# GpSimd's queue in a decoder layer: the sum of a state into y, ahead of the split of the next query and key weights

## The chip, the cores and the metric

One NeuronCore of a Trainium2 chip runs the whole layer in one launch. The time is the device time of one execution in microseconds (us). GpSimd is the engine that the profile calls POOL, VectorE is DVE, ScalarE is ACT, TensorE is PE (PEld its weight loads), and SyncE (SP) issues the loads. Each engine works off a queue of its own in program order, and semaphores tie the queues together.

## The reference

A decoder layer on 4 sequences of 256 tokens and width 256, cut to what matters:

```python
x = layernorm(x + attn(x))                 # 16 heads of 128, causal
x = layernorm(x + ssm(ctx, z=x))           # 16 states, 256 channels
x = layernorm(x + moe(x))                  # 16 experts, top 4, and a shared one

# attention, a head
q, k, v = x @ W_Q.T, x @ W_K.T, x @ W_V.T
out += softmax(mask(q @ k.T / sqrt(128))) @ v @ W_O.T

# state space model, a state n
dA = exp(dt * A[n]); dBu = dt * u * B[n]
state = scan(state * dA + dBu)             # along the 256 tokens
y += state * C[n]                          # the sum into y
```

## The kernel before

TensorE multiplies in float32 by parts: each operand is split into a rounded part `hi` (type fp32r) and a rest `lo`, and three products are added. So every weight needs a split: `hi` is a copy, `lo` is raw minus hi.

The attention's 16 heads and the scans of the state space model run at the same time. TensorE works on the heads. VectorE and ScalarE drain its results, make the softmax, and in between do the scans: 16 states times 2 halves of the tokens make 32 steps, j = 0 to 31, two a head. A step j is:

- ScalarE: `da` (line 745), an exponential
- GpSimd: `dbu` (`make_dbu`, line 476), 128x1024, once the scan j-2 is done, since there are two buffers
- VectorE: the scan into `state` (line 1042), and the product of state and C into `stage` (`times_c`, line 1050), called `cstate` in the code, again with two buffers
- GpSimd: `add_y` (line 484) issues a DMA that adds `cstate` to `y`. It waits for the product of step j and until the sum of step j-1 has landed, since sums into the same y must not overlap:

```python
pool.wait_ge(cmul, j + 1)
pool.wait_ge(y_summed, 16 * j)
```

VectorE's product of step j needs the buffer that the sum of step j-2 reads.

Besides this GpSimd splits the weights: `wqk` (query and key, 128x512), `wv` (128x512) and `wo` (128x256), each out of a raw buffer that SyncE fills again once the split is done. In the loop ScalarE makes `wqk_hi` (line 801) and GpSimd only its lo (`lo_part`, line 625). From head 8 on GpSimd makes both (lines 444 and 446).

The heads go in pairs. Pair 0 stands ahead of a loop, pairs 1 to 3 are in a loop (`whole_head` on GpSimd; in the trace pair 1 is at 100 to 141 us, pair 2 at 141 to 182, pair 3 at 182 to 223), and pairs 4 to 7 (heads 8 to 15, up to about 400 us) are written out (`tail_head`). In a pair's first head a, GpSimd has the dbu of step 2a, the sum of step 2a-2, the splits of wqk, wo and wv, the dbu of step 2a+1 and the sum of step 2a-1. The second head has the same without wv. VectorE's order in a pair p of the loop, steps numbered by j = 4p, without the softmax's row reciprocals:

- first head: q_lo, pT_lo, k_lo, scan j-1, z_lo, masks, product j-1, scan j
- second head: q_lo, pT_lo, product j, k_lo, scan j+1, z_lo, masks, product j+1, scan j+2, product j+2, v_lo

After the attention the experts run until the end of the span, with no scan beside them.

Of the kernel before, what the change touches and what calls it, by code (L numbers as in the profile page):

```python
# [105 lines left out]
def decoder_layer(nc, ins, out):  # L106
    with ExitStack() as ctx:
# [318 lines left out]
        def _(pool):  # L426
# [46 lines left out]
            def make_dbu(s, half, loads, j):  # L473
                pool.wait_ge(bc_load[s], loads)
                pool.wait_ge(scanned, j + 1)
                pool.tensor_tensor(dbu[:, s % 2, :].rearrange("p (m t) -> p m t", t=CH),  # L476
                                   dtu[:, :, half * CH:(half + 1) * CH],
                                   b_all[:, s, :].unsqueeze(1).to_broadcast([P, DM, CH]), ALU.mult).then_inc(dbu_done, 1)

            def add_y(s, half, j):  # L480
                pool.wait_ge(cmul, j + 1)
                pool.wait_ge(y_summed, 16 * j)
                pool.nop(nofuse=True)
                pool.dma_start(y[:, half, :, :].rearrange("p m t -> p (m t)"), cstate[:, s % 2, :], accum_op=ALU.add)\  # L484
                    .then_inc(y_summed, 16)

            def split_wqk(k, slot):
                pool.wait_ge(ld_wqk, 16 * (k + 1))
                split(wqk_raw[:, :], wqk_hi[slot], wqk_lo[slot], wqk_h, wqk_s, k + 1 if k < 4 else k - 5)

            def split_wo(k, slot):
                pool.wait_ge(ld_wo, 16 * (k + 1))
                split(wo_raw[:, :], wo_hi[slot], wo_lo[slot], wo_h, wo_s, k + 1)

            def split_wv(k, slot):
                pool.wait_ge(ld_wv, 16 * (k + 1))
                split(wv_raw[:, :], wv_hi[slot], wv_lo[slot], wv_h, wv_s, k + 1)
# [19 lines left out]
            def past_q(p, i):  # L517
                pool.wait_ge(filled, PRE_UNITS + PAIR_UNITS * p + HALF_UNITS * i + 1)

            def past_turn(p, i):  # L520
                pool.wait_ge(filled, PRE_UNITS + PAIR_UNITS * p + HALF_UNITS * i + P_U + 1)

            def whole_head(p, i, first):
                a = 2 * p + i
                s = (2 * a) % 4 if first else 2 * i
                loads = 32 if first else 32 * (p + 1)
                if not first:
                    make_dbu(s, 0, loads, 2 * a)
                if first:
                    past_q(p, i)  # L530
                    split_wqk(a + 2, i)
                else:
                    lo_part(wqk_raw[:, :], wqk_hi[i], wqk_lo[i], wqk_act, wqk_s, a - 1)
                if not first:
                    add_y(s, 0, 2 * a - 2)
                past_turn(p, i)
                split_wo(a + 1, 1 - i)
                if i == 0:
                    split_wv(p + 1, 0)
                if not first:  # L540
                    make_dbu(s + 1, 0, loads, 2 * a + 1)
                    add_y(s + 1, 0, 2 * a - 1)

            def scan_parts(j):
                make_dbu(j % 4, j // STATES, 32 * (j // 4 + 1), j)

            def sum_part(j):
                add_y(j % 4, j // STATES, j)

            def tail_head(a):  # L550
                p, i = a // 2, a % 2
                scan_parts(2 * a)
                past_q(p, i)
                if a == 8:
                    split_wqk(10, WQ_SLOT[10])
                elif a in (9, 10):
                    split_wqk(2 * a - 6, WQ_SLOT[2 * a - 6])
                elif a == 13:
                    split_wqk(16, WQ_SLOT[16])
                sum_part(2 * a - 2)  # L560
                if a in (8, 10, 12):
                    k = {8: 5, 10: 7, 12: 8}[a]
                    split_wv(k, WV_SLOT[k])
                if a == 9:
                    split_wo(10, 2)
                elif a == 15:
                    past_turn_last()
                    split_down(0, True)
                    split_gate_up(2, True)
                    split_gate_up(3, True)  # L570
                else:
                    past_turn(p, i)
                    if a == 14:
                        norm_scale(1, 0)
                    if a == 8:
                        split_wo(9, 1)
                    elif a in (10, 11):
                        split_wo(2 * a - 8, WQ_SLOT[2 * a - 8])
                    elif a == 14:
                        split_wo(16, WQ_SLOT[16])  # L580
                if a == 9:
                    split_wv(6, WV_SLOT[6])
                elif a == 13:
                    norm_scale(0, 0)
                scan_parts(2 * a + 1)
                if a in (8, 9, 10):
                    split_wqk(2 * a - 5, WQ_SLOT[2 * a - 5])
                elif a == 13:
                    split_wqk(17, WQ_SLOT[17])
                elif a == 14:  # L590
                    split_gate_up(0, True)
                    split_gate_up(1, True)
                sum_part(2 * a - 1)
                if a in (9, 10, 11):
                    split_wo(2 * a - 7, WQ_SLOT[2 * a - 7])
                elif a == 14:
                    split_wo(17, WQ_SLOT[17])
                elif a == 15:
                    split_down(1, True)

            def past_turn_last():
                pool.wait_ge(filled, PRE_UNITS + PAIR_UNITS * (PAIRS - 1) + HALF_UNITS + 1)
# [4 lines left out]
            def split_gate_up(n, both):  # L607
                k, i = raw_of(n), slot_of(n)
                pool.wait_ge(ld_gu[k], raw_count(n))
                if both:  # L610
                    split(gu_raw[k], gu_hi[i], gu_lo[i], gu_h, gu_s, both_count(n))
                else:
                    lo_part(gu_raw[k], gu_hi[i], gu_lo[i], gu_act, gu_s, n - 3)

            def split_down(n, both):
                k, i = raw_of(n), slot_of(n)
                pool.wait_ge(ld_dn[k], raw_count(n))
                if both:
                    split(dn_raw[k], dn_hi[i], dn_lo[i], dn_h, dn_s, both_count(n))
                else:  # L620
                    lo_part(dn_raw[k], dn_hi[i], dn_lo[i], dn_act, dn_s, n - 3)

            def lo_part(raw, hi, lo, hi_sem, lo_sem, n):
                pool.wait_ge(hi_sem, n)
                pool.tensor_tensor(lo, raw, hi.bitcast(F32), ALU.subtract).then_inc(lo_sem, 1)

            def norm_scale(order, half):
                ts = slice(4 * half, 4 * half + 4)
                pool.wait_ge(ln_eps, order + 1)
                pool.tensor_tensor(rstd[:, ts], veps[:, ts], mhalf[:, ts], ALU.pow).then_inc(ln_rstd, 1)  # L630
# [11 lines left out]
            pool.memset(probs[:, :, EXPERTS:EXPERTS + 8], -1.0).then_inc(consts, 1)  # L642

            whole_head(0, 0, True)
            first_steps()
            whole_head(0, 1, True)
            pool.wait_ge(y_init, DM)
            for j in range(2):
                make_dbu(2 + j, 0, 32, 2 + j)
                add_y(j, 0, j)  # L650
            with pool.Fori(1, LOOPED) as p:
                for i in range(2):
                    whole_head(p, i, False)
            pool.wait_ge(acc_set, 1)
            for a in range(2 * LOOPED, HEADS):
                tail_head(a)
# [1002 lines left out]
```

## Time and profile before

| | |
|---|---|
| median of 3 runs | 662.27 us (658.09 to 663.87) |
| profiled execution | 660.94 us, its span 659.1 us |
| busy: PE, DVE, ACT, POOL | 89%, 65%, 57%, 64% of the span |
| mean granted TensorE clock | 0.953 of full speed |
| stage of the scans and heads 2 to 15 | about 100 to 400 us of the span |
| `y<-stage` sums | 32, 6.8 us from issue to landing in the median |

The span runs from the first to the last instruction, and 1.8 us of the execution lie around it. The shares are means over stages that differ: up to about 400 us three engines take turns at the same buffers, and after 432 us TensorE is busy nearly all the time.

### The profile page before, as it was taken

To read this page: it belongs to the slowest core of one execution; us is meant where nothing else is said; L and a number is where in the kernel's file an instruction comes from. 1 tells how busy PE (TensorE), PEld (TensorE's weight loads), DVE (VectorE), ACT (ScalarE), POOL (GpSimd) and SP (SyncE) were. 2 spreads that over 40 slices of the span, in tenths; PEclk is the share of its full clock that TensorE was granted. 3 is DMA by queue.
4 is the path that set the end of the run, shared out by engine and by line. 5 is a ranking of instruction groups with operands and counts; after the bars stand their busy time and mean duration, and the time that the engine had idled before them with its cause. 6 is when DMAs were issued, how large, how long until landed. Compare 5 with 4: busy or idle time off the path is not lost.

```text
span 659.1 us, 10911 instructions
## 1 busy us (share of the span) xinstructions
PE 583.5 (89%) x3588; PEld 511.7 (78%) x3588; DVE 426.9 (65%) x829; ACT 377.6 (57%) x878; POOL 419.7 (64%) x360
## 2 busy tenths in 40 slices
PE   6789839989989899799979885799999999999994
PEld 4658738888978889688869874777888888888884
DVE  4647768978979789588786897465344443333334
ACT  5489645868768775676786864356444222222222
POOL 5915397737747658667253686775787666666652
PEclk9779788999999999899989897799999999999998
DMA  6042027464655635747275157635453344434321
GB/s 228 1 144 57 1 88 159 116 157 91 146 129 122 179 76 136 192 102 179 52 185 141 44 135 198 155 104 144 142 175 103 108 111 111 112 111 111 109 67 64
DMA packets 40003, 78.84 MB, mean 120 GB/s; under 512 B 4532, under 2 KB 13116, under 8 KB 39708
## 3 DMA queue, kind: packets, MB, share of 16 engines
q1 hardware_dynamic: 34880, 60.66, 32.0%
q0 software_dynamic: 4608, 16.78, 13.1%
q10 hardware_dynamic: 476, 0.92, 0.7%
q8 instruction: 20, 0.33, 0.2%
q14 instruction: 19, 0.16, 0.1%
HBM read 59.47 MB, written 2.10 MB: 93 GB/s over the span
## 4 chain that ended last, share of the span: by engine, by line
PE 58%; DVE 17%; ACT 11%; issue 7%; POOL 3%; DMA 2%; POOLq 0%; ACTq 0%; DVEq 0%; SPq 0%
PE ring L1302 14%; PE ring L1304 13%; PE ring L1303 13%; PE acc L1302 5%; PE acc L1304 4%; PE acc L1303 4%; DVE state L1042 4%; ACT prob L739 3%; ACT prob L737 2%; DVE stage L1050 2%; DMA y<-stage 2%; PE ring L1354 2%; ACT prob L730 1%; ACT prob L728 1%; DVE dtu L968 1%
## 5 line engine op out<-in xcount | busy, mean ns | idle before, releaser
L1236 DVE TENSOR_TENSOR over_v_hi<-over_pT_hi,ring 128x512 f32<-128x512 f32 x56 | 38.4, 686 | 124.1 <-PE ring L1304 119.0
L1302 PE MATMUL ring<-xT_hi,wqk_hi 128*128 128x512 f32 x208 | 87.0, 418 | 26.3 <-DVE v_lo L988 19.7
L476 POOL TENSOR_TENSOR dbu<-dtu,bc 128x1024 f32<-128x1024 f32 x32 | 79.9, 2497 | 30.7 <-DVE state L1042 30.6
L891 ACT ACTIVATE over_pT_hi<-ring 128x512 f32<-128x512 f32 x56 | 33.5, 599 | 99.1 <-PE ring L1304 97.2
L1303 PE MATMUL ring<-xT_lo,wqk_hi 128*128 128x512 f32 x208 | 83.9, 403 | 0.0
L1304 PE MATMUL ring<-xT_hi,wqk_lo 128*128 128x512 f32 x208 | 83.6, 402 | 0.0
L1042 DVE TENSOR_TENSOR_SCAN state<-da,dbu 128x1024 f32<-128x1024 f32 x32 | 77.4, 2419 | 1.7 <-POOL dbu L476 1.7
L1302 PEld LDWEIGHTS ring<-xT_hi,wqk_hi 128*128 128x128 f32 x208 | 41.0, 197 | 38.6 <-DVE v_lo L988 14.8
L1302 PE MATMUL ring<-xT_hi,over_u 128*128 128x512 f32 x144 | 59.1, 411 | 8.9 <-DVE over_v_hi L1236 5.1
L1244 DVE TENSOR_TENSOR over_v_hi<-over_v_hi,over_v_lo 128x512 f32<-128x512 f32 x56 | 55.3, 990 | 8.4 <-POOL q_lo L636 4.0
L636 POOL TENSOR_TENSOR q_lo<-over_v_hi,q_hi 128x512 fp32r<-128x512 f32 x28 | 36.7, 1328 | 34.9 <-ACT q_hi L898 34.9
L1303 PE MATMUL ring<-xT_lo,over_u 128*128 128x512 f32 x144 | 58.0, 403 | 0.0
L636 POOL TENSOR_TENSOR k_lo<-over_v_hi,k_hi 128x512 fp32r<-128x512 f32 x28 | 36.7, 1316 | 33.5 <-ACT k_hi L898 32.0
L1304 PE MATMUL ring<-xT_hi,over_u 128*128 128x512 f32 x144 | 58.0, 403 | 0.0
L484 POOL DMA_DIRECT2D y<-stage x32 | 28.4, 889 | 45.4 <-DVE stage L1050 21.4
L1050 DVE TENSOR_TENSOR stage<-state,bc 128x1024 f32<-128x1024 f32 x32 | 50.4, 1575 | 0.1
L1304 PEld LDWEIGHTS ring<-xT_hi,wqk_lo 128*128 128x128 f32 x208 | 40.7, 196 | 9.3
L1303 PEld LDWEIGHTS ring<-xT_lo,wqk_hi 128*128 128x128 f32 x208 | 41.0, 197 | 7.4
L1302 PE MATMUL ring<-k_hi,q_hi 128*128 128x128 f32 (+1 forms) x128 | 38.6, 302 | 7.2 <-DVE z_lo L988 6.7
L745 ACT ACTIVATE da<-dt,a_neg 128x510 f32<-128x510 f32 x64 | 42.4, 717 | 3.2 <-DVE state L1042 3.2
L1302 PEld LDWEIGHTS ring<-xT_hi,over_u 128*128 128x128 f32 x144 | 27.7, 192 | 16.6 <-DVE over_v_hi L1236 5.6
L728 ACT ACTIVATE prob<-prob,smin 128x128 f32<-128x128 f32 x64 | 25.0, 391 | 25.3 <-DVE smin L1030 25.3
(206 smaller groups left out, 1988.1 us busy)
## 6 DMA issues: line engine op xcount, KB each, us to landing
bc<-bc_dram SPq DMA_DIRECT2D x64, 256.0 KB, 4.6
y<-stage POOLq DMA_DIRECT2D x32, 512.0 KB, 6.8
over_v_lo<-w_blocks SPq DMA_DIRECT2D x16, 512.0 KB
over_v_lo<-w_blocks SPq DMA_DIRECT2D x24, 256.0 KB
wqk_raw<-in_wqk SPq DMA_DIRECT2D x18, 256.0 KB, 3.6
wv_raw<-in_wf SPq DMA_DIRECT2D x14, 256.0 KB, 2.8
wqk_raw<-in_wf SPq DMA_DIRECT2D x14, 256.0 KB, 2.8
dt<-in_wf SPq DMA_DIRECT2D x12, 256.0 KB, 3.1
```

The lines of the kernel that those rows point to most:

```text
L476: pool.tensor_tensor(dbu[:, s % 2, :].rearrange("p (m t) -> p m t", t=CH), dtu[:, :, half * CH:(half + 1) * CH], b_all[:, s, :].unsqueeze( ...
L636: pool.tensor_tensor(h_lo[i][:, s], hidw[:, s], h_hi[i][:, s].bitcast(F32), ALU.subtract)\
L728: act.activation(prob[:, b, 0:P], prob[:, b, 0:P], ACT.Exp, bias=smin[:, b, 0:1], scale=-1.0, accum_out=ssum[:, b, 0:1]).then_inc(exp_done, 1)
L745: part = act.activation(da[:, s, 2 * m:2 * m + 2, 1:], dt[:, m, half * CH:(half + 1) * CH].rearrange("p (b s) -> p b s", s=SEQ)[:, :, 1:], ...
L891: act.activation(silu_g[:, s], bank(2 + 2 * c), ACT.Silu).then_inc(silu_d, 1)
L1042: dve.tensor_tensor_scan(state[:, s, :], da[:, s].rearrange("p b s -> p (b s)"), dbu[:, s, :], 0.0, ALU.mult, ALU.add).then_inc(scanned, 1)
L1050: dve.tensor_tensor(cstate[:, s % 2, :].rearrange("p (m t) -> p m t", t=CH), state[:, s % 2, :].rearrange("p (m t) -> p m t", t=CH), c_all ...
L1236: dve.tensor_tensor(hid[:, s], silu_g[:, s], bank(3 + 2 * c), ALU.mult).then_inc(hid_d, 1)
L1244: dve.tensor_tensor(hidw[:, s], hid[:, s], w_unit[i][:, s], ALU.mult).then_inc(hidw_d, 1)
L1302: pe.matmul(dst, lhs[0], rhs[0], start=start and n == 0, stop=False, skip_group_check=True)
L1303: pe.matmul(dst, lhs[0], rhs[1], start=False, stop=False, skip_group_check=True)
L1304: mm = pe.matmul(dst, lhs[1], rhs[0], start=False, stop=n == last, skip_group_check=True)
```

## The change

GpSimd's sum of step 2a-2 is queued right behind the dbu of step 2a. In the loop it stood behind the lo of the query and key weights; in the written-out heads it stood behind the wait for the head's first projection (`past_q`) and behind the split of the query and key weights, where a head has one at this place (heads 8, 9, 10 and 13). No instruction is added, removed or changed.

```diff
-                if not first:
-                    make_dbu(s, 0, loads, 2 * a)
                 if first:
                     past_q(p, i)
                     split_wqk(a + 2, i)
                 else:
+                    make_dbu(s, 0, loads, 2 * a)
+                    add_y(s, 0, 2 * a - 2)
                     lo_part(wqk_raw[:, :], wqk_hi[i], wqk_lo[i], wqk_act, wqk_s, a - 1)
-                if not first:
-                    add_y(s, 0, 2 * a - 2)
                 past_turn(p, i)
                 split_wo(a + 1, 1 - i)
...
             def tail_head(a):
                 p, i = a // 2, a % 2
                 scan_parts(2 * a)
+                sum_part(2 * a - 2)
                 past_q(p, i)
                 if a == 8:
                     split_wqk(10, WQ_SLOT[10])
...
                     split_wqk(16, WQ_SLOT[16])
-                sum_part(2 * a - 2)
```

GpSimd's queue in a first head of the loop, before (a row is line, operation, out<-in, and what it waits for; ISA and REGISTER_ALU rows are waits and counters):

```order
L476 TENSOR_TENSOR dbu<-dtu,bc 128x1024 [waits scanned]
L624 REGISTER_ALU
L625 TENSOR_TENSOR wqk_lo<-wqk_raw,wqk_hi 128x512 [waits wqk_act]
L481 REGISTER_ALU
L482 ISA [waits cmul]
L484 DMA y<-stage 128x1024 [waits y_summed]
L521 ISA
L492 ISA [waits filled]
L444 TENSOR_SCALAR wo_hi<-wo_raw 128x256 [waits ld_wo]
```

And after the change:

```order
L476 TENSOR_TENSOR dbu<-dtu,bc 128x1024 [waits scanned]
L481 REGISTER_ALU
L482 ISA [waits cmul]
L484 DMA y<-stage 128x1024 [waits y_summed]
L622 REGISTER_ALU
L623 TENSOR_TENSOR wqk_lo<-wqk_raw,wqk_hi 128x512 [waits wqk_act]
L521 ISA
L492 ISA [waits filled]
L444 TENSOR_SCALAR wo_hi<-wo_raw 128x256 [waits ld_wo]
```

The lo of the query and key weights now stands behind the sum's two waits (`cmul`, `y_summed`), and right ahead of the output weights' split. In the second head of the loop the same two entries change places.

GpSimd's queue in head 9, before:

```order
L476 TENSOR_TENSOR dbu<-dtu,bc 128x1024 [waits scanned,bc_load2]
L444 TENSOR_SCALAR wqk_hi<-wqk_raw 128x512 [waits filled,ld_wqk]
L446 TENSOR_TENSOR wqk_lo<-wqk_raw,wqk_hi 128x512 [waits wqk_h]
L484 DMA y<-stage 128x1024 [waits cmul,y_summed]
L444 TENSOR_SCALAR wo_hi<-wo_raw 128x256 [waits ld_wo]
```

And after the change:

```order
L476 TENSOR_TENSOR dbu<-dtu,bc 128x1024 [waits scanned,bc_load2]
L484 DMA y<-stage 128x1024 [waits cmul,y_summed]
L444 TENSOR_SCALAR wqk_hi<-wqk_raw 128x512 [waits filled,ld_wqk]
L446 TENSOR_TENSOR wqk_lo<-wqk_raw,wqk_hi 128x512 [waits wqk_h]
L444 TENSOR_SCALAR wo_hi<-wo_raw 128x256 [waits ld_wo]
```

Here a whole split, hi and lo, moves behind the sum's waits.

## Rows read from the trace of the kernel before

**Rows 1.** Windows: us, busy of PE, PEld, DVE, ACT, POOL, clock, DMA.

```profile
141.00:182.00 41.00, 37.77 (x264) 34.37 (x264) 35.35 (x72) 30.80 (x83) 25.28 (x17) 1.00 0.56 127
...
266.00:289.00 23.00, 20.71 (x125) 18.19 (x126) 17.30 (x37) 15.19 (x41) 14.27 (x14) 0.93 0.56 152
```

**Rows 2.** The chain that ended last, pair 2: start, us, what.

```profile
172.50 0.25 DVE z_lo L988
...
175.39 0.32 DVE stage L1050
```

**Rows 3.** GpSimd in order, pair 2: start, us, operation [idle before <-releaser].

```profile
149.16 1.30 POOL L625 TENSOR_TENSOR wqk_lo<-wqk_raw,wqk_hi 128x512 fp32r<-128x512 f32 x1 [7.64 <-ACT wqk_hi L801]
150.39 0.86 POOL L484 DMA_DIRECT2D y<-stage  x1
...
152.49 2.58 POOL L444 TENSOR_SCALAR wv_hi<-wv_raw 128x512 fp32r<-128x512 f32 x1
...
156.40 2.40 POOL L476 TENSOR_TENSOR dbu<-dtu,bc 128x1024 f32<-128x1024 f32 x1
...
166.48 2.34 POOL L625 TENSOR_TENSOR wqk_lo<-wqk_raw,wqk_hi 128x512 fp32r<-128x512 f32 x1 [1.50 <-ACT wqk_hi L801]
168.84 0.88 POOL L484 DMA_DIRECT2D y<-stage  x1
169.46 2.72 POOL L444 TENSOR_SCALAR wo_hi<-wo_raw 128x256 fp32r<-128x256 f32 x1
...
172.95 2.41 POOL L476 TENSOR_TENSOR dbu<-dtu,bc 128x1024 f32<-128x1024 f32 x1
```

**Rows 4.** VectorE's instructions in order, pair 2.

```profile
152.36 2.31 DVE L1042 TENSOR_TENSOR_SCAN state<-da,dbu 128x1024 f32<-128x1024 f32 x1
...
157.98 1.91 DVE L1050 TENSOR_TENSOR stage<-state,bc 128x1024 f32<-128x1024 f32 x1
...
166.46 1.21 DVE L1050 TENSOR_TENSOR stage<-state,bc 128x1024 f32<-128x1024 f32 x1
...
169.51 2.48 DVE L1042 TENSOR_TENSOR_SCAN state<-da,dbu 128x1024 f32<-128x1024 f32 x1
...
175.31 1.22 DVE L1050 TENSOR_TENSOR stage<-state,bc 128x1024 f32<-128x1024 f32 x1
```

**Rows 5.** GpSimd beside VectorE at three meetings, pair 3 and head 8.

```profile
210.25 2.72 POOL L444 TENSOR_SCALAR wo_hi<-wo_raw 128x256 fp32r<-128x256 f32 x1
...
225.66 0.62 POOL L444 TENSOR_SCALAR over_u<-wqk_raw 128x512 fp32r<-128x512 f32 x1 [2.53 <-PE ring L1304]
...
239.57 1.27 POOL L446 TENSOR_TENSOR over_u<-wqk_raw,over_u 128x512 fp32r<-128x512 f32 x1
...
210.39 2.40 DVE L1042 TENSOR_TENSOR_SCAN state<-da,dbu 128x1024 f32<-128x1024 f32 x1
...
239.68 2.25 DVE L1050 TENSOR_TENSOR stage<-state,bc 128x1024 f32<-128x1024 f32 x1
```

**Rows 6.** Pair 1: GpSimd, VectorE, landing of the sum issued at 103.74.

```profile
103.74 0.88 POOL L484 DMA_DIRECT2D y<-stage  x1 [2.95 <-issue]
...
109.58 0.87 POOL L484 DMA_DIRECT2D y<-stage  x1
...
115.61 2.41 POOL L476 TENSOR_TENSOR dbu<-dtu,bc 128x1024 f32<-128x1024 f32 x1
...
117.21 1.89 DVE L1050 TENSOR_TENSOR stage<-state,bc 128x1024 f32<-128x1024 f32 x1
...
DMA to landing us min/median/max: 5.1/5.1/5.1
```

**Rows 7.** Head 9: GpSimd, VectorE, and TensorE's next projection.

```profile
251.83 0.88 POOL L484 DMA_DIRECT2D y<-stage  x1 [2.94 <-DMA y<-stage]
...
257.17 3.13 DVE L1050 TENSOR_TENSOR stage<-state,bc 128x1024 f32<-128x1024 f32 x1
...
267.22 0.77 PE L1302 MATMUL ring<-xT_hi,wqk_hi 128*128 128x512 f32 x1 [3.90 <-DVE v_lo L988]
```

## The prediction

> **What bounds the kernel.** I began with the busy time by stage. In pair 2 TensorE is busy for 37.8 of 41 us, VectorE for 35.4, GpSimd for 25.3, all at full clock [rows 1]: GpSimd has room, and nobody lacks its throughput. The chain that ended last says who sets the pace. In the second head of a pair it runs through VectorE: z_lo, the masks, the product into `stage` (the 175.39 row), the next scan, the reciprocals [rows 2]; it gets to TensorE again through ScalarE and v_lo. GpSimd isn't on it. So I then laid GpSimd's and VectorE's instructions side by side [rows 3, 4]. The reader is to see that they stop each other. The product at 157.98 takes 1.91 us beside GpSimd's dbu of 156.40 to 158.80, while the one at 175.31, with the next dbu (172.95 to 175.36) just over, takes 1.22; GpSimd's wv_hi takes 2.58 us beside the scan of 152.36, against 0.62 for a split's hi alone (225.66) [rows 3 to 5]. One of them has finished before the other goes on. So what matters here is less when the sum lands than at which moment each GpSimd instruction now meets a scan or a product.
>
> **What the sum itself gains.** Nothing waits for an earlier landing. VectorE's product needs the sum of two steps before, and no product in rows 4 starts late for it: each follows at once on the instruction ahead of it. In first heads the sum of 150.39 could go some us earlier, since GpSimd sat idle for 7.64 us ahead of it for ScalarE's wqk_hi [rows 3]. In second heads it can't: its product runs from 166.46 to 167.67 [rows 4], and it was issued at 168.84 [rows 3]. I cost the earlier landing at 0. A late weight costs nothing either: the lo is for the head after next in the loop, and SyncE's loads that queue behind it wait for later products.
>
> **Second heads of pairs 1 to 3.** Before, the lo was requested at 166.48, gave way to the product and was done at 168.82; then came the issue (0.62 us until wo_hi at 169.46) [rows 3]. Now the issue comes first, between 167.7 and 168.9, and the lo, 1.30 us long when nothing stops it (149.16), starts between 168.3 and 169.5. VectorE wants its scan at 169.51 [rows 4]. Two cases:
>
> - The lo holds on: the scan waits until 169.6 to 170.8, 0.1 to 1.3 us.
> - The scan gets in first, as at 210.39, when wo_hi had been recorded 0.14 us before it and still took 2.72 us, with the scan at 2.40 [rows 5]. The lo then runs behind the scan, and all behind it is 1.3 us late: the dbu of 172.95 runs from 174.25 to 176.66, right across the product of 175.31 [rows 3, 4], which ends 1.35 us late.
>
> Both delay VectorE where the chain runs through it. I take 1.1 us a pair, between the two, 3.3 us for three pairs; the bounds are 0.1 and 1.4 a pair.
>
> The Trainium skill ("SBUF — State Buffer", section "Who interferes with whom") says that a VectorE instruction with two SBUF inputs and a GpSimd instruction that reads SBUF exclude each other, and that issue order decides who blocks. By that rule the lo at 169.46 would beat the scan at 169.51 and hold it for 1.25 us, and the sum below would be 0.45 us higher. The trace agrees on the exclusion, but at 210.25 the earlier start lost.
>
> **First head of pair 1.** The sum issued at 103.74 landed 5.1 us later, at 108.8, and the next one may go only then; before, it went at 109.58 behind the lo [rows 6]. It can hardly go earlier now, so the lo goes behind it and everything after is one lo late. The dbu of 115.61 (2.41 us) ends at 119.3 in place of 118.0, and the product of 117.21, which already took 1.89 us for it, ends 1.3 us later [rows 6]. The reciprocals stand behind that product and ScalarE's normalising behind them: I take 1.2 us, bounds 0 and 1.3.
>
> **First heads of pairs 2 and 3.** Here the sum goes well before the lo, which still starts at 149.16. What follows loses the issue's 0.62 us, and up to 0.3 us more, since the first instruction behind an issue seems to start slowly. So wv_hi moves from 152.49 to between 151.6 and 151.9, is done 0.62 us later [rows 5], and wv_lo is requested between 152.25 and 152.55, with the scan wanted at 152.36 [rows 3, 4]. That is a tie. If wv_lo wins, the scan loses about as much as the product at 239.68, which lost to a lo begun 0.11 us earlier: 2.25 against 1.22 us, 1.03 us [rows 4, 5]. If it loses, nothing is late, and the dbu of 156.40, now earlier, leaves the product of 157.98 some of its 0.69 us over 1.22. I take that as 0, since ScalarE, which waits behind that product, has exponentials of its own to finish, and keep it as a bound. One of the two heads counts as lost: 1.0 us, bounds -1.4 and 2.1.
>
> **Heads 8 to 15.** Only heads 8, 9, 10 and 13 have a split between. In head 9 the sum waited for a landing until 251.83 [rows 7]. It will again, with the split's 1.9 us (0.62 and 1.27, [rows 5]) now behind it. Everything GpSimd does then in heads 9 to 11 comes some 2 us later and meets other products and scans. The product of 257.17 had lost 1.9 us to a dbu (3.13 against 1.22), so this one may get away; others lose in turn. I followed the order by hand through these heads: first a gain of about 2 us, then three meetings at about 1 us each lost. I take +0.6, bounds -2.3 and +2.5. Heads 8 and 13 have idle time in front of the next dbu and cost 0. In head 15 the sum no longer waits for TensorE: worth 0.3 at most, taken as 0.
>
> **The sum.** 3.3 + 1.2 + 1.0 + 0.6 = 6.1 us, on the profiled execution's 660.94 us (span 659.1 and 1.8 around it): 667.0 us. The median of the runs is 662.27, 1.3 us above the profiled one, and on it the sum gives 668.4.
>
> **Rivals.**
>
> - No cost in the loop (661 to 664). The ties fall to VectorE and the chain has slack behind its scans. For it: GpSimd is at 25 of 41 us. Against it: the chain that ended last stays on VectorE right behind the second head's scan [rows 2]. It would leave the tail's 0.6 and one or two meetings: 662.
> - Faster, by head 9. The late split takes GpSimd's dbu out of the way of the product of 257.17. That gives up to 0.8 us on VectorE's chain (the rest is taken by the dbu's next meeting), and TensorE's 3.90 us of idle before 267.22 shrinks [rows 7]. TensorE then might not fall to the lower clock, as it did there: 0.93 granted over 23 us against 1.00 is 1.6 us of full clock [rows 1]. That is 2.3 us. It decides if the loop loses less than this: with no cost in the loop 660.94 - 2.3 = 658.6.
> - The clock falls in the loop too. If VectorE is late by 1.3 us only at the pair's end, TensorE idles longer ahead of the next projection, and as behind the 3.90 us of head 9 it may drop to 1.2 GHz for a while, at about 1.6 us each. Three pairs: 667.0 + 4.8 = 671.8. Against it: where the scan itself is late, TensorE's work moves with it and the gap doesn't grow.
> - That the change doesn't do what it says is excluded for the order, but the sum being issued no earlier in second heads and in head 9 is part of the forecast.
>
> **How the numbers follow.** The forecast with 664 to 670.5 has 0.55, no cost in the loop 0.22, faster by head 9 0.08, the clock 0.15. The range is 658.5 to 671.8: it leaves out half of each outer case. A measurement of this kernel can tell about 1% (6.6 us) from no change. Faster by over 1% needs 655.6, below every case: 0.03. Slower by over 1% is above 668.9 on the median: the clock case and under half of the forecast's, 0.39. The rest, 0.58, is within 1%.
>
> **What would show it.** In the changed trace: in second heads of the loop the scan of line 1042 takes over 3 us, or the product of line 1050 behind it takes 2.5 in place of 1.22, and a pair takes 42 to 43 us in place of 41. In pair 1's first head the product takes over 3 us. In the first heads of pairs 2 and 3 wv_lo and the scan start within 0.1 us of each other. In head 9 the gap ahead of TensorE's projection and the clock behind it tell of the second rival. I am wrong if the pairs keep their length: then the lo found room or the delays had slack. The weakest point is the ties, which hang on a tenth of a microsecond, and after each the timeline differs from the one that I read.

## The result and the profile after

The changed kernel takes 671.76 us in the median of 4 runs (667.67 to 673.65), the one before 661.72 (658.09 to 663.87): ratio 1.0149, 95% interval 1.0084 to 1.0215. The forecast was 667.0 (668.4 on the runs' median) and its range ended at 671.8, 0.04 us above the measured median. The profiled execution took 672.04 us (span 670.2, granted clock 0.951) against 660.94 (659.1, 0.953): 11.1 us more, where the sum of the prediction had 6.1.

To see where they lie I cut the span at each pair's first v_lo. Windows of the changed kernel, pairs 1 to 5 (us, busy of PE, PEld, DVE, ACT, POOL, clock, DMA):

```profile
98.85:144.00 45.15, 40.87 (x255) 37.33 (x256) 40.73 (x74) 30.71 (x83) 29.09 (x19) 0.88 0.61 131
144.00:186.89 42.89, 38.79 (x275) 35.38 (x274) 36.78 (x73) 30.72 (x83) 21.74 (x16) 1.00 0.50 123
186.89:229.52 42.63, 37.79 (x264) 34.36 (x264) 34.58 (x73) 30.62 (x83) 22.66 (x16) 1.00 0.53 122
229.52:271.75 42.23, 37.97 (x250) 34.24 (x251) 36.35 (x72) 29.77 (x81) 26.49 (x22) 0.96 0.50 120
271.75:321.00 49.25, 41.79 (x281) 37.85 (x279) 34.37 (x72) 30.24 (x81) 36.27 (x28) 0.93 0.55 137
```

The same cuts of the kernel before:

```profile
99.20:141.37 42.17, 39.14 (x264) 35.37 (x264) 36.63 (x74) 30.66 (x83) 30.18 (x19) 0.96 0.62 141
141.37:182.23 40.86, 37.77 (x264) 34.37 (x264) 35.58 (x73) 30.66 (x83) 24.91 (x17) 1.00 0.56 126
182.23:223.00 40.77, 37.77 (x264) 34.37 (x264) 33.36 (x73) 30.63 (x83) 25.63 (x16) 1.00 0.54 129
223.00:266.39 43.39, 38.20 (x264) 34.43 (x264) 36.64 (x73) 29.75 (x81) 29.61 (x27) 1.00 0.54 123
266.39:308.80 42.41, 39.54 (x264) 35.44 (x264) 33.25 (x72) 29.77 (x81) 28.44 (x23) 0.96 0.63 153
```

The reader is to see three things. The loop's pairs are 3.0, 2.0 and 1.9 us longer, 6.9 together. Pair 4 (heads 8 and 9) is 1.2 us shorter. Pair 5 (heads 10 and 11) is 6.8 us longer, and that was not forecast. The start is 0.35 us shorter, pair 6 the same, the rest 1.1 us shorter.

**The loop.** VectorE in the changed kernel (start, us, operation): the first product of pair 1, the scan of its second head, then the scan of the first and the one of the second head of pair 2.

```profile
116.87 2.60 DVE L1048 TENSOR_TENSOR stage<-state,bc 128x1024 f32<-128x1024 f32 x1
...
129.08 3.73 DVE L1040 TENSOR_TENSOR_SCAN state<-da,dbu 128x1024 f32<-128x1024 f32 x1
...
155.26 3.42 DVE L1040 TENSOR_TENSOR_SCAN state<-da,dbu 128x1024 f32<-128x1024 f32 x1
...
173.49 3.17 DVE L1040 TENSOR_TENSOR_SCAN state<-da,dbu 128x1024 f32<-128x1024 f32 x1
```

GpSimd beside them:

```profile
128.39 0.88 POOL L484 DMA_DIRECT2D y<-stage  x1 [4.04 <-DMA y<-stage]
129.00 1.58 POOL L623 TENSOR_TENSOR wqk_lo<-wqk_raw,wqk_hi 128x512 fp32r<-128x512 f32 x1
...
155.24 1.29 POOL L446 TENSOR_TENSOR wv_lo<-wv_raw,wv_hi 128x512 fp32r<-128x512 f32 x1
...
172.25 0.88 POOL L484 DMA_DIRECT2D y<-stage  x1 [3.25 <-DVE stage L1048]
172.86 1.58 POOL L623 TENSOR_TENSOR wqk_lo<-wqk_raw,wqk_hi 128x512 fp32r<-128x512 f32 x1
174.13 2.72 POOL L444 TENSOR_SCALAR wo_hi<-wo_raw 128x256 fp32r<-128x256 f32 x1
```

In second heads the lo starts 0.61 us behind the sum, 0.08 or 0.63 us ahead of the scan, and the scan takes 3.73 and 3.17 us in place of the 2.4 to 2.48 of [rows 4, 5]. Then wo_hi, next on GpSimd, takes 2.72 us as it did at 169.46 [rows 3], for it waits for the scan in both kernels; new is that the scan waits for the lo first. In the first head of pair 2 wv_lo starts 0.02 us ahead of the scan and keeps its 1.29 us; the scan takes 3.42 in place of the 2.31 of [rows 4]. In pair 1 the product takes 2.60 in place of 1.89: it waits for the rest of a dbu that starts 0.7 us later in the pair than that of [rows 6]. Over the whole kernel the 32 scans were busy for 77.4 us and are now for 83.7.

**Head 9.** The sum waits for the landing of the one before it, as it did (the 258.48 row answers to the 251.83 of [rows 7]), and the split comes behind it. Before, the split was made inside this wait and 2.94 us of it were idle; now all 5.09 us are. So the dbu is late and lets the product go first: 1.33 us in place of 3.13.

```profile
258.48 0.88 POOL L484 DMA_DIRECT2D y<-stage  x1 [5.09 <-PE ring L1302]
259.10 1.68 POOL L444 TENSOR_SCALAR wqk_hi<-wqk_raw 128x512 fp32r<-128x512 f32 x1
...
266.09 4.36 POOL L476 TENSOR_TENSOR dbu<-dtu,bc 128x1024 f32<-128x1024 f32 x1
...
266.19 0.39 PE L1300 MATMUL ring<-wv_hi,xT_hi 128*128 128x256 f32 x1 [2.11 <-POOL over_x_res L446]
```

TensorE's 3.90 us of idle before 267.22 [rows 7] have no counterpart, and the pair is 1.2 us shorter. But the gap isn't won as a whole. GpSimd's split of the value weights (`over_x_res`) is late too, TensorE idles 2.11 us for it ahead of 266.19, and the value projection that uses it, at 260.3 to 263.0 before, now stands at 270.7 to 273.2 and fills the place of the gap. The lower clock came either way, behind the 3.90 us of idle as behind the 2.11: from 262 to 274 us the granted clock is 0.86 in both kernels. And GpSimd is behind, and in head 10 it stays so (GpSimd from 275.45 on, then TensorE):

```profile
275.45 2.40 POOL L476 TENSOR_TENSOR dbu<-dtu,bc 128x1024 f32<-128x1024 f32 x1
...
280.63 0.88 POOL L484 DMA_DIRECT2D y<-stage  x1 [2.78 <-issue]
...
284.23 3.13 POOL L446 TENSOR_TENSOR wv_lo<-wv_raw,wv_hi 128x512 fp32r<-128x512 f32 x1
...
290.86 1.59 POOL L444 TENSOR_SCALAR over_u<-wqk_raw 128x512 fp32r<-128x512 f32 x1
292.54 3.11 POOL L446 TENSOR_TENSOR over_u<-wqk_raw,over_u 128x512 fp32r<-128x512 f32 x1
...
295.70 0.80 PE L1300 MATMUL ring<-xT_hi,over_u 128*128 128x512 f32 x1 [5.70 <-POOL over_u L446]
296.29 0.63 PE L1301 MATMUL ring<-xT_lo,over_u 128*128 128x512 f32 x1
```

And the same place in the kernel before:

```profile
266.10 2.37 POOL L476 TENSOR_TENSOR dbu<-dtu,bc 128x1024 f32<-128x1024 f32 x1
...
281.24 2.38 POOL L476 TENSOR_TENSOR dbu<-dtu,bc 128x1024 f32<-128x1024 f32 x1 [4.89 <-DVE state L1042]
...
284.30 1.27 POOL L446 TENSOR_TENSOR over_u<-wqk_raw,over_u 128x512 fp32r<-128x512 f32 x1
...
285.62 0.50 PE L1302 MATMUL ring<-xT_hi,over_u 128*128 128x512 f32 x1 [0.82 <-POOL over_u L446]
285.95 0.39 PE L1303 MATMUL ring<-xT_lo,over_u 128*128 128x512 f32 x1
```

TensorE begins its work on head 11 with the projection for head 12, and there it wants every split up to number 15 (the code has 16 for `WQ_NEED[12]`). Before, this split ended at 285.57 (284.30 and 1.27) and TensorE had waited 0.82 us for it. Now it ends at 295.65 and TensorE waits 5.70 us. Behind the wait its matmuls take 0.63 us in place of 0.39 up to 300.6: the clock has fallen to 1.2 GHz. Where do 4.7 us of lateness (counted from the pair's start) come from? GpSimd starts the dbu of 275.45 4.0 us later than before. Up to the end of wo_lo it loses 2.8 more, by the wait for the sum's landing and by wv_lo (3.13 us, behind a scan). It gets back the 4.89 us of idle that stood before 281.24. The split of 290.86 then takes 4.8 us in place of 2.0, for it runs against a product and a scan. The chain that ended last shows it, and GpSimd wasn't on it here before:

```profile
273.34 4.51 DMA y<-stage
277.85 2.77 issue
...
284.23 3.13 POOL wv_lo L446
```

The 2.77 us called issue have no releaser in the profile, but they are the rest of the wait for the landing. Asked for the sum of 273.34 alone, the profile gives 6.8 us from issue to landing, so 280.14, and the next sum goes 0.49 us behind that. At 251.83 before and at 258.48 now, where a sum waited for a landing as well, it went 0.53 and 0.48 us behind it.

### The profile page after: what moved, and what is told of

Its sections match the earlier page's. It is cut to its first block, busy times and chain, and to the rows that moved or that the text cites. A ratio compares the mean times of both kernels' runs of the same rounds, so it can differ in the third digit from the quotient of the medians.

```text
span 670.2 us, 10909 instructions
## 1 busy us (share of the span) xinstructions
PE 583.2 (87%) x3588; PEld 512.4 (76%) x3588; DVE 432.5 (65%) x829; ACT 378.6 (56%) x878; POOL 418.1 (62%) x360
## 4 chain that ended last, share of the span: by engine, by line
PE 56%; DVE 14%; ACT 9%; issue 8%; POOL 7%; DMA 5%; POOLq 0%; DVEq 0%; SPq 0%; ACTq 0%
PE ring L1300 14%; PE ring L1301 13%; PE ring L1302 13%; PE acc L1300 5%; PE acc L1302 4%; PE acc L1301 4%; DMA y<-stage 4%; DVE state L1040 3%; ACT prob L737 2%; DVE stage L1048 2%; POOL dbu L476 2%; ACT prob L735 2%; DVE z_lo L986 1%; ACT prob L728 1%; ACT prob L726 1%
## 5 line engine op out<-in xcount | busy, mean ns | idle before, releaser
L1300 PE MATMUL ring<-xT_hi,wqk_hi 128*128 128x512 f32 x208 | 85.3, 410 | 21.8 <-DVE v_lo L986 15.1
L476 POOL TENSOR_TENSOR dbu<-dtu,bc 128x1024 f32<-128x1024 f32 x32 | 81.4, 2546 | 33.2 <-DVE state L1040 33.1
L1040 DVE TENSOR_TENSOR_SCAN state<-da,dbu 128x1024 f32<-128x1024 f32 x32 | 83.7, 2615 | 2.4 <-POOL dbu L476 2.4
L1300 PE MATMUL ring<-k_hi,q_hi 128*128 128x128 f32 (+1 forms) x128 | 39.2, 306 | 13.8 <-DVE z_lo L986 12.5
```

Source lines behind the costliest of these rows:

```text
L1040: dve.tensor_tensor_scan(state[:, s, :], da[:, s].rearrange("p b s -> p (b s)"), dbu[:, s, :], 0.0, ALU.mult, ALU.add).then_inc(scanned, 1)
L1300: pe.matmul(dst, lhs[0], rhs[0], start=start and n == 0, stop=False, skip_group_check=True)
```

## The experiments

Theory A: in the loop each moved lo collides with a scan or product by itself, and head 9's move costs only by the late split 15. Theory B: the sum's new place, its wait or the lower clock make the loss, whatever stands behind it. In the expectations "head 11's projection" is the one at the start of TensorE's work on head 11, and "head 15's weights" are split number 15.

**The loop's part alone, and the tail's part alone.** The first kernel has only the diff's first hunk, the second only its other two.

> The change in the loop alone (heads 2 to 7), heads 8 to 15 as before. First theory: in the loop GpSimd's moved instructions stop VectorE's scans, and this is worth what the three pairs lost in the changed kernel's trace, 3.0 + 2.0 + 1.9 = 6.9 us; so 1.010 of the time before, with pair lengths of 45.2, 42.9 and 42.6 us and scans of over 3 us in second heads. Rival: the loop's delays are mostly taken up later and only the written-out heads cost time; then under 1.004.

> The change in the written-out heads 8 to 15 alone, the loop as before. First theory: heads 8 and 9 gain 1 to 2 us, then TensorE waits some 5 us in front of head 11 for GpSimd's split of load 15 and runs its projection at the lower clock behind that wait; in all 4 to 5 us, 1.007. Rival: that wait came only from how the loop's delay fell in with these heads; then within 0.3% of before.

Measured: loop 668.23 us against 660.27 of before, ratio 1.0109 [1.0085, 1.0134]; tail 667.64, ratio 1.0105 [1.0067, 1.0143]. Each part costs about 7 us by itself. In the loop's kernel the pairs take 44.4, 42.6 and 43.0 us and pairs 4 and 5 what they took before (43.4 and 42.7). In the tail's kernel pairs 2 and 3 are as before, 40.8 each, pair 4 is 42.2 and pair 5 48.4, 4.9 us more together, as expected. The two add up to some 4 us more than the whole change cost by its ratio, but that one's interval is wide (5.6 to 14.2 us) and just holds their sum. Both profiled executions had 13.65 us at the lower clock around the start of pair 1, where the kernel before had 10.24. In the tail's kernel, whose pair 1 is untouched, it took 43.7 us in place of 42.2 and began 1.2 us later. So whole times differ by 2 to 3 us for reasons outside the change, and I go by the pairs' lengths at equal clock wherever I can. Beside this pair 1 of 43.7 us, with the same 13.65 us, that of the loop's kernel (44.4) is only 0.7 us longer: its product took 1.22 us, and only its scan was late (3.17 us).

**All but head 9.**

```diff
+                if a != 9:
+                    sum_part(2 * a - 2)
                 past_q(p, i)
...
+                if not (a != 9):
+                    sum_part(2 * a - 2)
```

> The whole change except in head 9, whose split of load 12 stays ahead of its sum. First theory: the late split of head 9 is what makes GpSimd late for head 10, so TensorE's 5.7 us wait in front of head 11 goes down to about 1 us; loop loss 6.9 stays, in all 1.010. Rival: head 10's own moved sum, which waits for a landing, is enough; then the wait stays at 3 us or more and the time near the changed kernel's 1.015.

Measured: 667.32 us, ratio 1.0106 [1.0085, 1.0127]. Pairs 1, 2 and 5 in the windows:

```profile
98.34:142.51 44.17, 39.17 (x264) 35.45 (x264) 40.53 (x74) 30.73 (x83) 29.04 (x19) 0.96 0.60 134
142.51:185.16 42.65, 37.76 (x264) 34.36 (x264) 36.75 (x74) 30.64 (x83) 21.75 (x16) 1.00 0.53 124
...
271.12:314.00 42.88, 39.75 (x264) 35.55 (x264) 33.51 (x73) 29.79 (x81) 28.84 (x23) 0.96 0.64 150
```

Pair 1 has the clock of before, 0.96, and is 2.0 us longer. So the loop costs 2.0 + 1.8 + 1.8 = 5.6 us by its collisions in an execution that starts like these two. The further 1.0 us of pair 1 in the changed kernel (granted clock 0.88) goes with a lower clock there: the late scan makes z_lo late, TensorE idles 1.51 us for it ahead of 133.44, and then runs at 1.2 GHz up to about 140 us. In this kernel the same idle is 1.42 us and the clock stays; why it fell in one and not in the other is open. Pair 5 is back at 42.9: TensorE's wait in it is 0.82 us again. Heads 8, 10 and 11 cost half a microsecond at most: pair 4 is as before and pair 5 0.5 us longer.

**Head 9 alone.** The loop and all other heads as before.

> Of the whole change only head 9's sum is moved; the loop and heads 8 and 10 to 15 are as before. By the theory that the move in head 9 alone makes head 15's weights late, TensorE waits 5.7 us for GpSimd's split ahead of head 11's projection (0.82 before), pair 4 is 1.1 us shorter, pair 5 some 6 us longer, and the time is 4.9 us above before: 666 to 667. Rival: the wait needs heads 8 and 10 moved as well; then it stays under 2 us and the time is within 1 us of before.

Measured: 667.09 us against 661.13, ratio 1.0079 [1.0053, 1.0105].

```profile
225.14:267.37 42.23, 37.97 (x262) 34.24 (x263) 36.36 (x72) 29.76 (x81) 26.63 (x22) 1.00 0.49 121
267.37:315.59 48.22, 39.71 (x268) 35.77 (x266) 34.06 (x73) 29.98 (x81) 36.36 (x28) 0.93 0.58 140
```

Pair 4 gains 1.2 us and pair 5 loses 5.8, 4.7 together (5.2 by the ratio). TensorE's wait for the split is 5.70 us here too. One moved line in one head is about half of the whole loss.

**The whole change with split 15 earlier.** It goes ahead of head 10's second dbu:

```diff
+                if a == 10:
+                    split_wqk(15, WQ_SLOT[15])
                 scan_parts(2 * a + 1)
-                if a in (8, 9, 10):
+                if a in (8, 9):
                     split_wqk(2 * a - 5, WQ_SLOT[2 * a - 5])
```

> The whole change, and in head 10 the split of load 15 goes ahead of the dbu of step 21 in place of behind it. First theory: what TensorE waits for in front of head 11 is this split; it then ends some 3 to 5 us earlier, and most of the 5.7 us wait and of the lower clock behind it go, 1.008 to 1.011. Rival: the dbu pushed behind it holds VectorE's scan up instead and the time stays at 1.015.

Measured: 665.71 us, ratio 1.0069 [1.0052, 1.0086]. TensorE, windows, GpSimd:

```profile
289.06 0.50 PE L1302 MATMUL ring<-xT_hi,over_u 128*128 128x512 f32 x1 [0.57 <-POOL over_u L446]
...
270.31:313.24 42.93, 38.63 (x268) 34.66 (x266) 35.60 (x72) 29.73 (x81) 35.75 (x28) 1.00 0.65 156
...
287.71 1.29 POOL L446 TENSOR_TENSOR over_u<-wqk_raw,over_u 128x512 fp32r<-128x512 f32 x1
```

The wait is 0.57 us, the pair 42.9, the clock 1.00. What is left is the loop's part, 5.5 us by its pairs, less what pair 4 gains (1.1) and with 0.5 us in pair 5. That settles the cause in the tail: it is this one split's lateness, and the clock that falls behind the wait.

**Second heads alone, first heads alone** (in the loop; `if i == 1:` or `if i == 0:` ahead of the moved `add_y`).

> Only the second heads of pairs 1 to 3 get the sum ahead of the lo; first heads and heads 8 to 15 are as before. By the theory that the lo, now begun after the product, holds up the scan at each place by itself (the changed trace has these scans at 3.73 and 3.17 us in place of 2.40 and 2.48), the scans of the three second heads stay at 3.2 to 3.7 us, the first heads' at 2.3 to 2.4, the pairs' lengths rise by about 1.2, 0.75 and 0.75 us, and the time by about 2.7 us: 663. Rival: the second heads' meetings come about only because the first heads ran late; then the scans are near 2.4 us and the time is that of before, 660.3.

> Only the first heads of pairs 1 to 3 get the sum ahead of the lo. By the theory that each place costs by itself, the first product of pair 1 takes 2.6 us in place of 1.9, the scans in the first heads of pairs 2 and 3 take 3.4 us in place of 2.3 (wv_lo in their way), those in the second heads stay at 2.4, and pairs grow by 0.7, 1.05 and 1.05 us: 2.8 us together, 663. With the second heads' 2.7 us that makes the 5.6 us that the loop costs in all. Rival: first heads have slack (ScalarE's exponentials cover the late scan), and the loop's loss is the second heads' alone: 660.3.

Measured: second heads 665.66 us against 661.9, ratio 1.0056 [1.0036, 1.0075]; first heads 663.52, ratio 1.0039 [1.0019, 1.0060]. Pair 2 in the first of these kernels: VectorE's scan of the second head, GpSimd's lo beside it, the window:

```profile
170.02 3.45 DVE L1043 TENSOR_TENSOR_SCAN state<-da,dbu 128x1024 f32<-128x1024 f32 x1
...
169.66 1.58 POOL L626 TENSOR_TENSOR wqk_lo<-wqk_raw,wqk_hi 128x512 fp32r<-128x512 f32 x1
...
141.85:183.70 41.85, 38.05 (x267) 34.45 (x265) 36.56 (x74) 30.67 (x83) 23.71 (x16) 1.00 0.54 125
```

In the other one pair 1's product, then the scan of pair 2's first head, GpSimd's wv_lo beside it, and pair 2:

```profile
115.13 1.22 DVE L1051 TENSOR_TENSOR stage<-state,bc 128x1024 f32<-128x1024 f32 x1
...
150.20 3.41 DVE L1043 TENSOR_TENSOR_SCAN state<-da,dbu 128x1024 f32<-128x1024 f32 x1
...
150.18 1.28 POOL L446 TENSOR_TENSOR wv_lo<-wv_raw,wv_hi 128x512 fp32r<-128x512 f32 x1
...
139.19:181.03 41.84, 37.75 (x264) 34.35 (x264) 35.94 (x72) 30.60 (x83) 22.89 (x17) 1.00 0.53 123
```

Second heads cost 1.0 and 1.2 us in pairs 2 and 3 (their scans 3.45 and 3.56 us), first heads 1.0 and 1.0 (both scans 3.41), and the two add up to 2.0 and 2.2, where the whole change cost 1.8 to 2.0. In pair 1 second heads cost 1.9 us, by a scan of 3.72 us and, behind 1.51 us of TensorE's idle, 3.4 us at the lower clock; with these the whole time is more above that of before (3.7 us) than the 2.7 I expected. Pair 1's first head costs nothing here: its product takes 1.22 us. There my expectation of 0.7 us missed. That pair begins under the lower clock for longer in this run, and the dbu, 112.81 to 115.21, was over in time.

**A short lo.** The loop's changed order, with the lo cut from 512 columns to 8; the rest of this lo is left out.

```diff
-                    lo_part(wqk_raw[:, :], wqk_hi[i], wqk_lo[i], wqk_act, wqk_s, a - 1)
+                    lo_part(wqk_raw[:, 0:8], wqk_hi[i][:, 0:8], wqk_lo[i][:, 0:8], wqk_act, wqk_s, a - 1)
```

> The changed order in the loop, with the lo of the query and key weights there cut from 512 to 8 columns; the rest of that lo is left out. If it is the lo's 1.3 us behind the sum that pushes GpSimd's next instructions into the scans and products, the three first heads lose nothing (pair 1's product 1.9 us or less, scans of pairs 2 and 3 at 2.3), and in the second heads wo_hi and wo_lo stand where the lo stood and hold the scan by 0.6 us at most: pairs of 41 to 41.5 us after the first, a time of 660 to 662. Rival: the sum's own place (its wait and its issue at that moment, or the clock) makes the loop longer: pairs of 42.6 us and 666 as with the full lo.

Measured: 662.19 us against 661.9, ratio 0.9998 [0.9976, 1.0020].

```profile
171.19 0.88 POOL L484 DMA_DIRECT2D y<-stage  x1 [3.25 <-DVE stage L1048]
171.80 0.51 POOL L623 TENSOR_TENSOR wqk_lo<-wqk_raw,wqk_hi 128x8 fp32r<-128x8 f32 x1
171.97 0.70 POOL L444 TENSOR_SCALAR wo_hi<-wo_raw 128x256 fp32r<-128x256 f32 x1
172.76 2.60 POOL L446 TENSOR_TENSOR wo_lo<-wo_raw,wo_hi 128x256 fp32r<-128x256 f32 x1
...
172.41 2.41 DVE L1040 TENSOR_TENSOR_SCAN state<-da,dbu 128x1024 f32<-128x1024 f32 x1
...
144.25:185.05 40.80, 37.75 (x264) 34.36 (x264) 34.90 (x74) 30.59 (x83) 19.43 (x16) 1.00 0.54 129
```

Sum, lo and wo stand in the changed order, the pairs take 40.80 and 40.78 us, and the scan 2.41. I had allowed 0.6 us for wo_lo; it came 0.35 us behind the scan, and it was wo_lo that waited (2.60 us). Theory B falls for the loop: the sum's place, its wait and its issue cost nothing. What costs is 1.3 us of other work shifted behind them. No run has the short lo in the old order, so what a shorter lo is worth by itself isn't shown; the pairs are as long as before to 0.06 us.

**Better than before?** The kernel before with split 15 earlier, and the same with head 9's sum moved too (the gain of pair 4 without the price in pair 5).

> The kernel before, with the split of head 15's query and key weights ahead of head 10's second dbu. If TensorE's 0.82 us of waiting ahead of head 11's projection is all that this split costs, that wait is gone or as short as 0.56 us and the time falls by 0.2 to 0.8 us. Rival: the dbu, now 1.9 us later, holds up a scan or a product, and the time is 0.5 to 1.5 us above before.

> The loop as before; of the change only head 9's sum is moved, and the split of head 15's query and key weights goes ahead of head 10's second dbu. By the theory that head 9's move by itself takes 1.1 us off its pair and costs later only through the late lo of head 15's weights (TensorE's 5.7 us wait), the wait ahead of head 11's projection is under 1 us, pair 4 takes 42.2 us, pair 5 42.5 to 42.9, and the time is 0.3 to 1.5 us under that of before: 659 to 660. Rival: GpSimd's backlog of two microseconds costs in other places too, and the time is 661 to 663.

> The same kernel as head9_split15, timed again over more rounds to see whether it beats the kernel before: ratio 0.998 if its pair 4 (42.2 us in place of 43.4) is kept, 1.000 if pair 5 (43.0 in place of 42.4) takes it back.

Measured: split 15 alone 662.44 us, ratio 1.0019 [0.9997, 1.0041]: its pair 5 is 0.4 us shorter (42.04), but the whole time isn't, and the fall that I expected isn't shown. With head 9's move 660.68, ratio 0.9980 [0.9957, 1.0002], and in the repeat 660.39, 0.9987 [0.9970, 1.0004]. In these two pair 4 is 42.2 and pair 5 42.9 to 43.0, so 0.6 to 0.7 us are left. It may be a gain of 0.1 to 0.2%; neither interval excludes none.

## Why the prediction was right, and where it was wrong

The direction and the mechanism in the loop were right. The sum of 6.1 us was nearly half short, and that the range held the time, by 0.04 us, was luck: its upper end was made for a lower clock at the end of each pair of the loop, and what filled it was a late split in head 10. By its steps:

- **Second heads, 3.3 us.** The scan of each gave way to the lo, the first of the two cases. Scans got 1.3 us longer in pair 1 and 0.7 in pair 2; alone, second heads cost 1.0 to 1.2 a pair. The 1.1 taken holds.
- **First head of pair 1, 1.2 us.** The product lost 0.7 us in the changed kernel and nothing where only first heads were changed: too high by 0.5 us or more. That "everything after is one lo late" didn't hold: GpSimd waits once for the scan of 111.5 in either order (wv_hi took 2.60 us at 111.68, now wo_lo 2.64 at 111.42), so the dbu came 0.7 us late and not 1.3. The product stayed under the 3 us named as a sign.
- **First heads of pairs 2 and 3, 1.0 us.** I called both a tie and counted one. wv_lo won both, by 0.02 and 0.03 us, and these scans took 3.4 us in every kernel with this part: 2.0 us. The same code meets in the same way in each pair, so one coin decides for both and not two. By the rule of the Trainium skill quoted in the prediction ("SBUF — State Buffer", section "Who interferes with whom"), that issue order decides, wv_lo blocks the scan, and here the trace agrees. It agrees for the lo of second heads too, and not, by the recorded starts, for the wo_hi of [rows 5]; there the measurement stands.
- **What the sum itself gains, 0.** Nothing in the loop speaks against it: with the short lo the pairs are as before.
- **"A late weight costs nothing."** This is the step that failed. It holds in the loop and not in head 10. Its split 15 had no slack: TensorE was already waiting 0.82 us for it, in a row that I hadn't looked for. The term for heads 8 to 15, +0.6 with a bound of +2.5, measured 4.7 us in head 9 alone and 5.7 in the changed kernel. TensorE's new 2.11 us of idle in head 9 is a late weight as well. I had followed GpSimd against VectorE through these heads and never asked TensorE what it waits for.
- **The rivals.** The gain by head 9 came, but as 1.2 us and not 2.3: the product got away and the 3.90 us gap went, while the part that hung on the clock didn't come, since TensorE now idled for the value weights and lost the clock behind that. It was paid back nearly five times over in the next pair. The clock fell in the second head of pair 1 (0.88 against 0.96, about 1 us) and behind the long wait of pair 5, not at each pair's end as that rival had it. No cost in the loop is refuted.

By the stretches of the profiled execution: 6.9 for the loop (5.6 of collisions, about 1 of pair 1's clock), -1.2 for pair 4 and 6.8 for pair 5 make 12.5 us; the start and the end are 1.4 us shorter, within what they vary by, and 11.1 us remain.

## What to carry to other kernels

In the loop, moving an instruction that only issues work was free by itself; what it cost was decided by the long instructions that it pushed behind it, and by what they then met on the other engine. In head 9 its wait cost as well, since the split that used to be made inside the wait now stands behind it: look at what fills a wait before moving the waiting instruction ahead of it. Before a delay is called free, look in the consumer's rows for a wait that already names the delayed producer: 0.82 us of waiting means that there is no slack at all. Meetings that repeat in a loop at the same clock can fall the same way each time, as they did in pairs 2 and 3 of every kernel here, so don't count half of them; pair 1, which begins under the lower clock, fell differently from one execution to the next.

## What the runs showed of the hardware

- The loser of a meeting waits for the winner's whole rest, and then the two alternate: lo (129.00), scan (129.08, 3.73 us), wo_hi (130.27, 2.72 us, against 0.40 alone), with no second GpSimd instruction let in between. The scan instruction takes part in this exclusion just as a product does.
- The recorded start is the winner's at 155.24 against 155.26, but wasn't at 210.25 against 210.39 [rows 5]. The GpSimd instruction of this second meeting stood right behind the issue of a sum, and such an instruction takes about 0.3 us longer with nothing in its way (the lo 1.58 us at 172.86 against 1.28 to 1.30, wo_hi 0.70 at 191.85 of the kernel before against 0.40). But this doesn't settle who wins. Right behind an issue, wo_hi lost to a scan recorded 0.13, 0.05 and 0.14 us after it (128.75, 169.51 and 210.39 of the kernel before), while the lo beat one recorded 0.08 us after it (129.00 and 129.08), and one 0.07 us after it with second heads alone (127.36 and 127.43). It was the tensor_scalar that lost and the tensor_tensor that won, each time; whether that is the reason is open.
- Where a sum waited for the landing of the one before it, it went about 0.5 us behind the landing (0.53 us at 251.83 before, 0.48 and 0.49 at 258.48 and 280.63 of the changed kernel).
- At full clock and with equal code the pairs of different executions agree to 0.1 us (pair 2: 40.77 to 40.86 in the five kernels that leave the loop alone), while the stretches at the lower clock around the start of the loop change from one execution to the next, 10.24 or 13.65 us. With pair 1 untouched, its end lay at 141.37 us in the first case and at 143.55 and 144.07 in the second.
